# A transformer block with routed experts: the last two expert tiles through one-hot matmuls, and the last token tile's residual and norm in another place of VectorE's order

### Which function is being tuned?

```python
x = x + xattn(layernorm(x), ctx_512, Wq, w_kc_q, w_kc_kv, W_qr, W_kr, Wo)
y = layernorm(x)
scores = softmax(einsum('bsh,eh->bse', y, router_w) + expert_bias)
top_w, top_idx = top_k(scores, 4);  top_w = top_w / sum(top_w)
act = silu(y @ gate_proj[e]) * (y @ up_proj[e])      # width 224, per expert e
x = x + sum over the 4 chosen e of top_w * (act @ down_proj[e])
```

### What was edited?

Scatters stop two tiles before the end. For the last two tiles VectorE compares a table of row numbers (made by GpSimd early on) with each tile's token numbers, giving two one-hot arrays of 128 x 1024, and TensorE multiplies these with the weighted tiles into four PSUM banks, ordered as the read-back chunks are. VectorE adds the banks to the chunks of `odd`, then those to the chunks of `even`. Two of the four chunks of `even` are now read by SP's queue instead of ScalarE's. GpSimd's loop over the fourth group of 8 tiles now has a condition around each tile.

Separately, VectorE's order around the last two token tiles is changed: residual and norm of the last tile come ahead of the tally of the tile before, the last tile's weights come ahead of its tally, and GpSimd does one scatter less before the last tile's exponentials.

```diff
+LAST_BANKS = (6, 7, 2, 3)
 def adds(used, a):
-    return (((used & (P - 1)) + (1 - a)) >> 1) * 16
+    return ((((used - 2) & (P - 1)) + (1 - a)) >> 1) * 16
 # SP
+    sp.wait_ge(added[0], sp.to_reg(adds(used, 0)))
+    for c in range(1, CH, 2):
+        sp.dma_start(SUMA[:, c, :], chunk(even, c)).then_inc(part_in[0][c], 16)
 # GpSimd
+    gp.wait_ge(c_done, 4)
+    gp.iota(ROWNO, [[1, T], [T, P]], base=0, channel_multiplier=0, ...).then_inc(rowno_done, 1)
-    place(T - 2, range(0, TOPK - 1))
+    place(T - 2, range(0, TOPK - 2))
     top(T - 1)
-    place(T - 2, range(TOPK - 1, TOPK))
+    place(T - 2, range(TOPK - 2, TOPK))
     place(T - 1)
-    with gp.Fori(PH // UN, SURE) as q:
+    with gp.Fori(PH // UN, SURE - 1) as q:
         for k in range(UN): add(q, k)
-    with gp.Fori(SURE, NG) as q:
-        with gp.If(used > UN * q):
+    with gp.Fori(SURE - 1, NG) as q:
+        with gp.If(used > UN * q + 2):
             for k in range(UN):
-                with gp.If(used > UN * q + k):
+                with gp.If(used > UN * q + k + 2):
                     add(q, k)
 # ScalarE
 def tail(q, k):
+    for a in range(2):
+        j = (k - 2 + a) % UN
+        act.wait_ge(idx_ready, UN * q + k - 1 + a)
+        act.activation(LAST_N[:, a:a + 1], IDX[:, j:j + 1], ACT.Copy).then_inc(last_n, 1)
     act_t(q, k - 1)
-    for c in range(CH):
+    for c in range(0, CH, 2):
         act.dma_start(SUMA[:, c, :], chunk(even, c)).then_inc(part_in[0][c], 16)
 # VectorE
+def one_hot(a):
+    dve.wait_ge(last_n, a + 1)
+    dve.tensor_scalar(LAST_OH[:, a, :, :], ROWNO..., LAST_N[:, a:a + 1], None, ALU.is_equal).then_inc(last_y, 1)
+def weigh_last(q, j, a):
+    g = UN * q + j
+    dve.wait_ge(y_done, g + 1)
+    dve.wait_ge(wc_done, g + 1)
+    dve.tensor_scalar(LAST_Y[:, a, :], bank[4 + j % 2][:, 0:D], WC[...], None, ALU.mult).then_inc(last_y, 1)
 def tail(q, k):
-    weigh(q, k - 2)
-    weigh(q, k - 1)
+    dve.wait_ge(rowno_done, 1)
+    one_hot(0)
+    weigh_last(q, k - 2, 0)
+    one_hot(1)
+    weigh_last(q, k - 1, 1)
     router(T - 2)
+    residual(T - 1)
     weights(T - 2)
+    norm2(T - 1)
+    product(0, 0)
     tally(T - 2)
-    residual(T - 1)
-    product(0, 0)
-    norm2(T - 1)
     product(0, 1)
     router(T - 1)
     product(0, 2)
+    weights(T - 1)
     tally(T - 1)
-    weights(T - 1)
     product(0, 3)
     for c in range(CH):
-        for a in range(2):
-            dve.wait_ge(part_in[a][c], 16)
+        dve.wait_ge(last_sum, c + 1)
+        dve.wait_ge(part_in[1][c], 16)
+        dve.tensor_tensor(SUMB[:, c, :], bank[LAST_BANKS[c]][:, :], SUMB[:, c, :], ALU.add).then_inc(odd_summed, 1)
+    for c in range(CH):
+        dve.wait_ge(odd_summed, c + 1)
+        dve.wait_ge(part_in[0][c], 16)
         dve.tensor_tensor(SUMA[:, c, :], SUMA[:, c, :], SUMB[:, c, :], ALU.add).then_inc(summed, 1)
 # TensorE, after the last tile
+def last_rows():
+    pe.wait_ge(last_y, 4)
+    for t in range(T):
+        to = bank[LAST_BANKS[t // 2]][:, (t % 2) * D:(t % 2 + 1) * D]
+        for a in range(2):
+            m = pe.matmul(to, LAST_OH[:, a, t, :], LAST_Y[:, a, :], start=(a == 0), stop=(a == 1))
+        if t % 2 == 1:
+            m.then_inc(last_sum, 1)
```

More of the change, by code:

```diff
@@ L159, in build @@
         ZERO = sb("ZERO", [P, D])
+        ROWNO = WKR[:, :, :].rearrange("p q n -> p (q n)")
+        LAST_OH = QREG[:, 0:2 * T * P].rearrange("p (a t n) -> p a t n", a=2, t=T)
+        LAST_Y = KVT[:, 0:8, :].rearrange("p b l -> p (b l)").rearrange("p (a i) -> p a i", a=2)
+        LAST_N = sb("LAST_N", [P, 2])
         SUMA = M[:, :, :, :].rearrange("p c h d -> p (c h d)").rearrange("p (c i) -> p c i", c=CH)
@@ L203, in build @@
         y_done, wc_done = sem("y_done"), sem("wc_done")
+        rowno_done, last_n, last_y, last_sum = sem("rowno_done"), sem("last_n"), sem("last_y"), sem("last_sum")
+        odd_summed = sem("odd_summed")
         rows = nc.dram_tensor("rows", (ROWS + P, XR), F32, kind="Internal").ap()
@@ L361, in _ @@
             gp.wait_ge(ropc, 1)
+            gp.wait_ge(c_done, 4)
+            gp.iota(ROWNO, [[1, T], [T, P]], base=0, channel_multiplier=0,
+                    allow_small_or_imprecise_dtypes=True).then_inc(rowno_done, 1)
             def rstd2(t):
@@ L861, in steps @@
                     weigh(q, k - BEHIND)
-            def tail(q, k):
-                weigh(q, k - 2)
-                weigh(q, k - 1)
+            def one_hot(a):
+                dve.wait_ge(last_n, a + 1)
+                dve.tensor_scalar(LAST_OH[:, a, :, :], ROWNO.rearrange("p (t n) -> p t n", t=T), LAST_N[:, a:a + 1], None,
+                                  ALU.is_equal).then_inc(last_y, 1)
+            def weigh_last(q, j, a):
+                g = UN * q + j
+                dve.wait_ge(y_done, g + 1)
+                dve.wait_ge(wc_done, g + 1)
+                dve.tensor_scalar(LAST_Y[:, a, :], bank[4 + j % 2][:, 0:D], WC[:, j % UN:j % UN + 1], None,
+                                  ALU.mult).then_inc(last_y, 1)
+            def tail(q, k):
+                dve.wait_ge(rowno_done, 1)
[3 more added lines that the diff above has]
+                weigh_last(q, k - 1, 1)
             def tiles_of_experts():
@@ L1310, in _ @@
                             tail(q, k)
+            def last_rows():
[6 more added lines that the diff above has]
+                        m.then_inc(last_sum, 1)
+            last_rows()
 _OUT = ((B, S, D), "float32")
```

### Where does the old version spend its time?

How to read it: one execution, slowest core, us unless ns; L and a number is a source line. 1 busy time by engine, 2 the same in 40 slices (tenths; PEclk the granted TensorE clock), 3 DMA queues, 4 the chain that set the end, 5 groups by cost and what they waited for, 6 DMA issues and landing times.

```text
span 259.3 us, 6631 instructions
## 1 busy us (share of the span) xinstructions
PE 230.2 (89%) x2022; PEld 172.6 (67%) x2023; DVE 117.7 (45%) x415; ACT 127.5 (49%) x497; POOL 113.7 (44%) x101
## 2 busy tenths in 40 slices
PE   8769979999999999999969999999999999999200
PEld 6668958888888888885646566666666666666100
DVE  0453381447658585766558532332333233333104
ACT  1516285876868687687134243444434444444000
POOL 2151000011647254373576765665654564565600
PEclk9979999999999999999999999999999999999855
DMA  7999999999853021127221597565665665434587
GB/s 238 392 413 419 298 304 427 427 293 225 259 188 108 23 89 46 64 77 206 86 86 65 97 226 125 94 119 86 105 102 70 118 105 65 61 41 45 60 258 251
DMA packets 22366, 43.82 MB, mean 169 GB/s; under 512 B 2768, under 2 KB 17104, under 8 KB 21840
## 3 DMA queue, kind: packets, MB, share of 16 engines
q1 hardware_dynamic: 13456, 29.75, 36.1%
q0 software_dynamic: 7152, 9.59, 22.1%
q10 hardware_dynamic: 1728, 4.10, 4.3%
HBM read 28.33 MB, written 15.11 MB: 167 GB/s over the span
## 4 chain that ended last, share of the span: by engine, by line
PE 70%; DMA 12%; DVE 4%; ACT 4%; issue 4%; POOL 2%; SPq 1%; ACTq 1%; POOLq 0%; DVEq 0%
PE bank L1216 19%; PE bank L1048 11%; PE bank L1242 11%; PE bank L1103 5%; DMA WORK<-kcqp_b 5%; ACT WORK L504 4%; PE bank L1076 4%; PE bank L1066 4%; DMA even<-WORK,IDX 3%; PE bank L1089 3%; PE bank L1205 3%; PE bank L1231 3%; DMA M<-even 2%; PE bank L992 2%; POOL rows L388 2%
## 5 line engine op out<-in xcount | busy, mean ns | idle before, releaser
L1216 PE MATMUL bank<-WGU,XNT 128*128 (+1 forms) x156 | 65.0, 539 | 0.0
L388 POOL DMA_INDIRECT rows<-XE,PLACE x32 | 32.1, 1003 | 34.6 <-DVE PLACE L797 25.5
L418 POOL DMA_INDIRECT even<-WORK,IDX x20 | 31.2, 1561 | 22.0 <-ACT IDX L566 13.1
L1242 PE MATMUL bank<-STAGE,CA 112*128 (+1 forms) x156 | 40.1, 380 | 0.0
L504 ACT ACTIVATE WORK<-bank,NM 128x64 f32<-128x64 f32 x128 | 38.1, 352 | 3.2 <-DVE NM L685 3.1
L418 POOL DMA_INDIRECT odd<-WORK,IDX x19 | 29.6, 1556 | 20.0 <-ACT IDX L566 9.3
L1216 PEld LDWEIGHTS bank<-WGU,XNT 128*128 128x128 f32 x156 | 26.5, 190 | 14.5 <-issue 14.5
L1103 PE MATMUL bank<-N,WORK 128*128 128x256 f32 x128 | 31.5, 390 | 0.9 <-ACT WORK L440 0.9
L440 ACT ACTIVATE XNT<-bank 128x256 f32<-128x256 f32 (+1 forms) x44 | 17.8, 404 | 29.5 <-PE bank L1205 29.5
L843 DVE TENSOR_TENSOR WORK<-WORK,bank 128x224 f32<-128x224 f32 x39 | 15.1, 386 | 37.8 <-ACT WORK L586 37.7
L586 ACT ACTIVATE WORK<-bank 128x224 f32<-128x224 f32 x39 | 13.9, 358 | 37.1 <-PE bank L1216 37.1
(11 more groups left out here) (130 smaller groups left out, 302.1 us busy)
## 6 DMA issues: line engine op xcount, KB each, us to landing
WGU<-wgu SPq DMA_DIRECT2D x1, 7168.0 KB, 29.6
XNF<-rows SPq DMA_DIRECT2D x40, 136.5 KB, 2.4
STAGE<-wd SPq DMA_DIRECT2D x1, 3584.0 KB, 36.0
rows<-PADR SPq DMA_DIRECT2D x1, 2184.0 KB, 24.7
STAGE<-wq SPq DMA_DIRECT2D x4, 512.0 KB, 15.3
STAGE<-woT SPq DMA_DIRECT2D x2, 1024.0 KB, 20.3
WORK<-kcqT_a SPq DMA_DIRECT2D x2, 512.0 KB, 9.2
X<-x ACTq DMA_DIRECT2D x2, 512.0 KB, 8.9
```

The source lines that it names most:

```text
L388: gp.indirect_dma_start(out=rows, out_offset=bass.IndirectOffsetOnAxis(ap=PLACE[:, t % XB, k:k + 1], axis=0), in_=XE[:, t % XB, :], in_off ...
L418: gp.indirect_dma_start(out=even if j % 2 == 0 else odd, out_offset=bass.IndirectOffsetOnAxis(ap=IDX[:, j % UN:j % UN + 1], axis=0), in_=Y ...
L1216: last = pe.matmul(bank[2 + j % 2][:, 0:2 * F], XGT[:, j % 2, c, :], WGU[:, bass.ds(e, 1), c, :].rearrange("p a f -> p (a f)"), start=(c = ...
L1242: last = pe.matmul(bank[4 + j % 2][:, 0:D], ACT_T[:, j % 2, c, :], WD[:, bass.ds(e, 1), c, :].rearrange("p a f -> p (a f)"), start=(c == 0 ...
```

### How fast was the old version?

| what | us |
|---|---|
| median of 3 runs (263.67 to 266.44) | 266.39 |
| the profiled execution's own time | 261.15 |
| its span in the profile | 259.3 |
| TensorE busy (share of the span) | 230.2 (89%) |
| VectorE busy | 117.7 (45%) |
| ScalarE busy | 127.5 (49%) |
| GpSimd busy | 113.7 (44%) |

### What happened to the run time?

New time over old: 0.9742, so faster.

| kernel | median us | executions | ratio of the changed kernel to the kernel before |
|---|---|---|---|
| before, timed beside the changed one | 265.03 (263.40 to 266.44) | 4 | |
| changed | 256.25 (255.20 to 256.95) | 4 | 0.9742, 95% interval 0.969 to 0.9794 |

The change makes the kernel 2.6% faster, some 6.8 us (0.0258 x 265.03). All ratios here leave out executions more than 1.5% above the shortest of their kernel, and of the four of before two (266.39 and 266.44 us) are that far above its shortest (261.15), so that the ratio need not be the quotient of the two medians (0.967). The profiled execution of the changed kernel took 256.95 us with a span of 255.1, that of the kernel before 261.15 with a span of 259.3.

The account below looks back on a forecast made before the run. Bound at the end by a serial chain of scatters and read-back, around 130 us by TensorE's wait for the last tile's norm; 2.2 and 1.2 us make 3.4, and with perhaps smaller fixed costs 266.4 becomes 262.8 us, range 258.5 to 265.8.

Parts of the forecast that it names:

- The level that it started from: Whole kernel: the time before the change was taken as 266.4 us, to become 262.8 us.
- The matmuls, not the scatters, then set the end: At the kernel's end: sixteen one-hot matmuls finish at 250.9 us, tile 36's read-back at about 249 to 250.
- the engine work: At the end: two one-hot arrays of 1.2 to 1.7 us each, two products of 0.48, matmuls 7.7 us.
- the scatter that is left with its read-back: At the end: tile 36's scatter still lands at 244.4 us, its read-back comes in at about 249 to 250.
- The ending as a whole: From tile 36's product to the last store: the span ends at 257.1 instead of 259.3 us, 2.2 us saved.
- The middle: Around 130 us: earlier residual and norm remove most of TensorE's 1.78 us gap; 1.2 us taken as saved.
- The strongest way to the other side: In the last matmuls: TensorE idles some 2 us before, its clock halves, 7.7 us become 15, time 270 us.

### Why was the prediction wrong?

The direction was right and so was where the change acts; the size was not. The forecast was 262.8 us, a saving of 3.4 us, with a range that ended at 258.5; measured were 256.25 us and a saving of 2.6% (interval 2.1 to 3.1), some 6.8 us.

**The main cause of the outcome** is that two shortened chains add up: the ending without the last two scatters is worth 1.5% by itself (ratio 0.9854, interval 0.9814 to 0.9895, some 3.9 us, where 2.2 were forecast), and the new order around the last token tile 1.2% by itself (ratio 0.9883, interval 0.9839 to 0.9927, some 3.1 us, where 1.2 were forecast). Their product is 0.974, the ratio of the whole.

**The level that it started from.** The forecast took 3.4 us off 266.39, the median of three executions of which two were above 266. In the later comparisons the same kernel had medians of 265.03, 264.21 and 262.70 us, and 256.25/0.9742 is 263.0. About half of the miss of 6.5 us is this level; the rest is that both halves were forecast too small. The profiled execution at hand, 261.15, was the hint that 266.39 was high.

**"The matmuls, not the scatters, then set the end": wrong.** Tile 36 is the last whose scatter goes into `even`, one of the two accumulators in DRAM; tiles 37 and 38 now go through one-hot arrays and matmuls. Counted from the end of VectorE's product for tile 36, the forecast had the last bank of the matmuls added after 11.8 us and `even` read back after 9.2 to 10.2. In the profile of the changed kernel it was the other way round: 10.3 and 11.5 us. Two terms failed.

The first is the engine work, 1.5 us too dear. The sum took 1.2 us for a one-hot array, of a range of 1.2 to 1.7, and it took 0.75; the matmuls took 7.17 us instead of 7.7. The price of the array had been scaled from an operation of 256 elements at 0.42 us, from which neither the fixed share nor the rate can be read. The 0.75 us for 1,024 elements are 0.73 ns an element, against 1.35 ns in an addition of two tensors (0.69 us for 512). In the Trainium skill, "VectorE: DVE Perf Modes", section "Mode 2×_2P — use both read ports for one tensor", an operation on one float32 tensor in SBUF can make two results per cycle; the 0.75 us agree with that.

The second is the scatter that is left with its read-back, 1.3 to 2.3 us too cheap: the scatter was taken over unchanged, to land at 244.4, and took 5.15 us instead of 3.89; the read-back was put at 4.6 to 5.6 us behind the landing and took 5.65. With the first term alone put right the matmuls would still have come last, if barely. They stay close: VectorE waits for the read-back only 0.28 to 1.28 us in the three profiles with all 16 matmuls. With half of the one-hot matmuls left out the time did not move (ratio 0.974, where 0.961 would have been due), which with that wait shows that the scatter and the read-back set the end.

**The ending as a whole: 2.2 us forecast.** From the start of the product of tile 36 to the end the kernels with scatters to the last tile took 19.75 to 20.0 us in four profiles, those with the one-hot ending 16.6 to 17.5 in four (one of them with half of the matmuls): 2.8 us less on average. That the forecast of 2.2 comes so near is luck, since its two wrong terms cancel. The scatter that was removed had been worth 4.6 to 5.0 us plus 0.76 of issue, 5.6 on average, so that half was given back. Of this 1.6 us are the last scatter into `even`: it took 4.8 to 6.4 us in the four profiles of the new ending, against 3.8 to 3.9 for the same tile's scatter in the four with the old one. The other 1.2 us lie behind its landing: from there to the end of the span it takes 9.6 to 11.1 us, where the old ending took 9.0 to 9.5 behind its last scatter. In the changed kernel's profile all four final additions, 2.50 us together, come behind the wait for `even`; before only one came behind the last chunk. What makes the scatter longer is not shown: the read-back of `odd` now runs beside it, which suggests a collision, and the old last scatter (4.6 to 5.0 us), too, ran beside that read-back. In the Trainium skill, "DMA: Bandwidth & Descriptors", section "Issuing engines are not separate DMA queues", transfers started by different engines run on the same 16 DMA engines and interleave; the longer scatter agrees. Whether moving the read-back away would restore the 3.9 us wasn't tried, nor the second queue for the read-back of `even` by itself.

**The middle: 1.2 us forecast.** The forecast was that the earlier norm removes TensorE's 1.78 us wait, that the last tile's first scatter moves from 139.0 to 137.8, and that only these 1.2 us reach the tiles behind the tables. The wait went, and the scatter came at 137.73. The step that failed is the last, that only the 1.2 us count: counted from the start of TensorE's second expert tile, the first tile behind the tables (which need all tokens' places) gained 2.0 us on average. Counted so, it came 20.8 to 21.2 us later in three profiles with the new order, 22.5 to 23.4 in four with the old one (two of these with three matmuls on zeros in that wait; the execution with a lowered clock is left aside). The last tile's scatters now follow those of the tile before without the gap of 1.68 us, so that the last of the four starts 1.5 us earlier (141.52 instead of 142.99), and in this pair of profiles it landed in 2.9 us instead of 3.6.

**What stays open.** 2.8 and 2.0 us make 4.8 of the 6.8 us; by the timed runs of the two halves some 1.1 us are missing in each. These 2 us are in the typical execution of the kernel before (263 to 264 us) but not in its two profiled ones (261.15 and 261.41), so that no trace shows them. Kernels with the old order ranged over 4 to 7 us from execution to execution (the kernel before from 261.27 to 268.20), the three with the new order over 0.8 to 1.8 us, of 4 executions each, too few to compare ranges. That a lowered TensorE clock behind the removed wait is the reason was tested: with the wait filled with matmuls on zeros the kernel before took 0.9981 of its time (interval 0.9945 to 1.0017) and the kernel with the one-hot ending and the old order 0.9865 instead of 0.9854. So the clock behind that wait can be at most a part. For other places there is only the mean granted clock of each execution: when the kernel before ran once more, executions of 263.44, 263.84 and 263.89 us had 0.963 to 0.964, no less than the profiled one of 261.41 us (0.963), which speaks against the clock as the reason in these; those of 264.27 to 264.55 us had 0.957 to 0.958. Whether it is the transfers between the last token scatters and the first gathered tile (the wait for that tile was 0.4 to 1.3 us in four profiles with the old order, 2.48 in the one with a lowered clock, and 0.65 to 1.1 in three with the new) wasn't settled.

**The strongest way to the other side** was a clock at half in the last matmuls. It did not come: TensorE idled 1.06 us ahead of them, where some 2 us were feared, the granted clock in them was 1.00 (2.4 GHz), and a matmul record took 0.224 us (7.17 us for 32).

### What carries over to other kernels?

When a serial chain of DMAs is replaced by engine work, price the rest of the chain as well, with what will now run beside it: here the remaining scatter and read-back set the end, and that scatter, with a read-back beside it, took 1.6 us longer than before. Scale the price of an operation from a row of its own kind and size, or bound it by two rows, and take the level of a forecast from many executions rather than three. Work of the next item that is ready while an engine waits for another belongs into that wait, all the more if transfers of a later stage hang on it.

### What did the runs show of the hardware?

Behind the same 1.8 us of idle time of TensorE, in the same stretch of the program, the granted clock was 1.00 (2.4 GHz) in two profiles of the kernel before, and 0.69 and 0.74 over the next 6 us in one execution with the one-hot ending and the old order, a mean between the levels of 1.2 and 2.4 GHz; there a gate and up product of four records took 2.87 us instead of 1.67. In that execution the second drop, 0.60 and 0.83, came behind 2.48 us of idle time. In the Trainium skill, "TensorE: Matmul & The Clock Gate", section "What's actually happening", the clock's default is throttled and activity releases it; the drop behind idle time agrees.

With half of the last matmuls left out the scatter beside them took longer, not shorter (6.35 us against 5.15), in the one profile of each; the reason is not known.
